# Two early feed-forward strides of a transformer block: four tile products replaced by seven quarter products, and a change of basis cut into tile pairs

**Trace summary.** One profiled execution on the slowest core, in us unless ns is written; L12 is line 12 of the kernel. 1 busy time (PEld: TensorE's weight loads), 2 busy tenths in 40 slices (PEclk: granted clock), 3 DMA queues, 4 the chain that ended last, 5 costly groups with the idle time before them and its releaser, 6 DMA issues.

```text
span 1429.1 us, 27546 instructions; the slowest of 8 cores (1423.3 to 1429.1 us)
## 1 busy us (share of the span) xinstructions
PE 1352.7 (95%) x9456; PEld 708.7 (50%) x9456; DVE 1070.8 (75%) x1532; ACT 682.6 (48%) x1061; POOL 342.9 (24%) x325
## 2 busy tenths in 40 slices
PE   4899999999999978999899999999999999999996
PEld 3566776676766643444334444444444444444432
DVE  5466657887788776754788888888888888888785
ACT  3677777777777736542223232323232323232456
POOL 2000000000000011102645324424523532532133
PEclk9999999999999999999999999999999999999998
DMA  8952101322321585503330331232133033035064
GB/s 149 188 117 61 61 31 47 118 86 87 113 94 71 90 192 174 191 20 60 59 59 6 55 60 20 40 60 35 25 60 49 12 59 60 1 60 118 18 219 177
DMA packets 46583, 114.29 MB, mean 80 GB/s; under 512 B 4177, under 2 KB 8401, under 8 KB 46417
## 3 DMA queue, kind: packets, MB, share of 16 engines
q0 software_dynamic: 31440, 69.51, 25.2%
q1 hardware_dynamic: 15010, 43.02, 9.1%
HBM read 129.59 MB, written 26.21 MB: 109 GB/s over the span
## 4 chain that ended last, share of the span: by engine, by line
PE 75%; DVE 6%; ACT 5%; DVEq 5%; issue 4%; DMA 3%; ACTq 2%; POOL 0%; SPq 0%; POOLq 0%
PE psB L1054 41%; PE psP L441 9%; PE psB L1007 8%; PE psP L483 5%; PE psP L622 4%; PE psZ L972 3%; DMA xt<-x_own 1%; PE psPt L413 1%; DVEq L1103 1%; DVE oacc L1576 1%; ACT eK L1754 1%; ACT sK L1755 1%; DVE st L1101 1%; DVE pk L1159 1%; DMA xt<-x_carry 1%
## 5 line engine op out<-in xcount | busy, mean ns | idle before, releaser
L1576 DVE TENSOR_TENSOR oacc<-oacc,psB 128x1024 f32<-128x1024 f32 x357 | 434.8, 1218 | 101.9 <-PE psB L1054 100.5
L1833 ACT ACTIVATE h<-psZ 128x1024 bf16<-128x1024 f32 x127 | 129.9, 1023 | 524.6 <-PE psZ L972 524.5
L1054 PE MATMUL psB<-wc,hs 128*128 128x512 bf16 x816 | 201.6, 380 | 1.1 <-DVE oacc L1576 1.1
L1054 PE MATMUL psB<-wc,h 128*128 128x512 bf16 x816 | 192.8, 379 | 1.9 <-DVE oacc L1576 1.9
L1007 PE MATMUL psB<-wc,h 128*128 128x512 bf16 x816 | 183.2, 379 | 3.0 <-ACT h L1835 1.8
L441 PE MATMUL psP<-xT,wk_bf 128*128 128x256 bf16 x1024 | 127.5, 277 | 5.8 <-DMA wk_bf<-wqkvT 3.8
L483 PE MATMUL psP<-wv_bf,xT 128*128 128x512 bf16 x512 | 130.1, 379 | 0.6 <-DVE ctx L1226 0.6
L1835 ACT ACTIVATE h<-psZ 128x1024 bf16<-128x1024 f32 x127 | 129.3, 1018 | 0.0
L1054 PEld LDWEIGHTS psB<-wc,h 128*128 128x128 bf16 x816 | 79.5, 98 | 99.0 <-issue 13.5
L1007 PEld LDWEIGHTS psB<-wc,h 128*128 128x128 bf16 x816 | 76.9, 98 | 98.2 <-issue 11.8
L1054 PEld LDWEIGHTS psB<-wc,hs 128*128 128x128 bf16 x816 | 75.1, 97 | 97.9 <-issue 34.9
(11 more groups left out here) (198 smaller groups left out, 2027.1 us busy)
## 6 DMA issues: line engine op xcount, KB each, us to landing
wc<-wcT POOLq DMA_DIRECT2D x32, 1024.0 KB, 14.6
xl<-x_own SPq DMA_DIRECT2D x16, 512.0 KB, 4.3
ao_dr<-ao SPq DMA_DIRECT2D x32, 256.0 KB, 2.2
ai<-ao_dr POOLq DMA_DIRECT2D x16, 512.0 KB, 5.9
xt<-x_own POOLq DMA_DIRECT2D x16, 512.0 KB, 5.3
x_dr<-xt POOLq DMA_DIRECT2D x16, 512.0 KB, 3.3
y_out<-oacc SPq DMA_DIRECT2D x15, 512.0 KB, 5.9
xl<-x_carry SPq DMA_DIRECT2D x14, 512.0 KB, 5.3
```

The costliest lines, as they stand in the source:

```text
L1054: m = t.matmul(psB[:, c:c + 512], lhs, rhs, start=(rg == 0 and P in ("P1", "P5", "P6", "P7")), stop=(rg == 3), skip_group_check=True)
L1576: v.tensor_tensor(q, q, AP(psB, (ph % 2) * 1024, [[2048, 128], [512, 2], [1, 512]]), op=ALU.add).then_inc(S["v_oa"], 1)
L1833: a.activation(hb[st % 3][:, b * 2048:b * 2048 + 1024], ps[:, 0:1024], AF.Gelu)
```

**Old kernel.**

- time, median of 3 runs: 1435.07 us (1434.3 to 1572.22)
- the profiled execution: 1430.8 us, span 1429.1 us on the slowest core
- TensorE (PE) busy: 1352.7 us, 95%
- VectorE (DVE) busy: 1070.8 us, 75%
- ScalarE (ACT) busy: 682.6 us, 48%
- GpSimd (POOL) busy: 342.9 us, 24%
- granted TensorE clock: 0.991 to 0.994 on the eight cores

**Computes.**

```python
def reference(...):
    x = L0_attn_x                                            # (4, 4096, 1024) f32
    # attention with random features, 16 heads, causal; layer norm before and after
    x = x + _layernorm(_L0_attn_ref(_layernorm(x), ...))
    # feed-forward
    x = x + _layernorm(_L0_ffn_ref(_layernorm(x), ...))
    return x

def _L0_ffn_ref(x, rail_maker, rail_up_proj, w_cproj):
    xr = x.reshape(b, t, 64, 16)
    y = jnp.einsum('btri,hrij->bthrj', xr, rail_maker)
    z = jnp.einsum('bthrj,hrkj->bthrk', y, rail_up_proj)
    h = jax.nn.gelu(z.reshape(b, t, -1), approximate=False)  # (b, t, 16384)
    return h @ w_cproj.T                                     # (16384 -> 1024)
```

**Modification.**

- `SEVEN` now holds for group 1 in blocks 2 and 3 too: strides 5 and 7 go by seven products. The set of sums of `wc` that group 1 uses is the one of group 2 (`t_set`), and GpSimd makes group 1's sums (`wsums(1)`) after it has sent the last residual tile out.
- The turn of a block's basis was one piece: for blocks 1, 2 and 3 at the end of group 1's stride (strides 3, 5, 7), for block 0 inside stride 9. It is now two pieces of tile pairs, at the third and fourth tile of the plain strides 3, 4, 6 and 8 (`TURN`). Where the next stride goes by seven products, its first sum `hs1` follows the second piece.
- In the strides that take roots, ScalarE's copy of the first turned tile stands ahead of the roots instead of behind them: the roots move from the last tile of a stride to the first tile of the next, behind `tl`.
- `hs1` and `hs2` lie elsewhere in memory. GpSimd waits for the two halves of `wc` one by one.

```diff
-SEVEN = [2 <= g < NG - 1 and (g, tb) != (2, 0) for g, tb in STR]
+SEVEN = [g == 1 and tb >= 2 or 2 <= g < NG - 1 and (g, tb) != (2, 0) for g, tb in STR]
-FIRST7 = SEVEN.index(True)
+def t_set(grp):
+    return grp % 2 if grp > 1 else 0
+TURN = ((1, 1), (0, 2), (0, 3), (2, 0))
...
                 if SEVEN[st]:
                     for i in range(7):
                         product(st, i, 0)
+                        if i == 0 and NA + 2 * st - 1 < NT:
+                            late_tl(NA + 2 * st - 1)
                         if i in (1, 4):
                             rails_batch(2 * st + 2 + i // 4)
                         product(st, i, 1)
...
+            def turn_pair(tile):
+                lo, hi = (tile - 2) * 1024, tile * 1024
+                v.drain()
+                for c in (hi, lo + 512):
+                    v.tensor_tensor(oacc[:, c:c + 512], oacc[:, hi + 512:hi + 1024], oacc[:, c:c + 512],
+                                    op=ALU.subtract)
...
                 if SEVEN[st]:
-                    if st == FIRST7:
-                        hsum1(st)
+                    if STR[st - 1] in TURN:
+                        v.drain()
                     gather(st, 0, 1, 1)
...
                     hsum4(st)
-                    if st == FIRST7:
-                        turn_basis(0)
                     gather(st, 3, 1, 0)
...
-                    if grp == 1 and tb and tt == 3:
-                        turn_basis(tb)
+                    if (grp, tb) in TURN and tt >= 2:
+                        turn_pair(tile)
+                    if (grp, tb) in TURN and tt == 3 and SEVEN[st + 1]:
+                        hsum1(st + 1)
...
                 if SEVEN[st]:
+                    if NA + 2 * st - 1 < NT:
+                        tl(NA + 2 * st - 1)
                     gelu(2 * st + 2)
...
-                    if tt == 3 and NA + 2 + T // 2 < NT:
-                        rstd3_two(NA + 2 + 2 * st)
+                    if tt == 0 and NA < NA + 2 * st < NT:
+                        rstd3_two(NA + 2 * st)
...
             def wsums(grp):
-                w, q, k = wcb[grp % 2], grp % 2, 16 * (grp - 2)
+                w, q, k = wcb[grp % 2], t_set(grp), 16 * (grp - 1)
                 after = BASE[STR.index((grp - 1, 1))] + 3
-                for hf in range(2):
-                    g.wait_ge(S["dwc%d%d" % (q, hf)], 16 * (grp // 2 + 1))
+                g.wait_ge(S["dwc%d0" % (grp % 2)], 16 * (grp // 2 + 1))
+                if grp == 2:
+                    g.wait_ge(S["p_cp"], BASE[STR.index((1, 3)) + 1])
...
                     else:
+                        if grp == 1 and c == 0:
+                            g.wait_ge(S["p_cp"], BASE[STR.index((1, 1)) + 1])
                         if grp == 2 and c == 0:
-                            g.wait_ge(S["p_cp"], BASE[FIRST7])
+                            st = STR.index((2, 0)) + 1
+                            g.wait_ge(S["p_cp"], BASE[st])
+                            g.wait_ge(S["v_S"], 4 * NSEVEN[st] + 1)
...
+            wsums(1)
```

More of the change, by code:

```diff
@@ L242, in build_nc @@
         railsM = sb("railsM", (128, 32 * 128), BF16)
+        with nc.sbuf_tensor("hs1", [128, 1024], BF16) as hs1, \
+             nc.sbuf_tensor("hs2", [128, 1024], BF16) as hs2:
+            pass
         omega_bf = sb("omega_bf", (128, 1024), BF16)
@@ L287, in build_nc @@
         ai = [sb("ai0", (128, DM), F32), sb("ai1", (128, DM), F32)]
-        with nc.sbuf_tensor("hs1", [128, 1024], BF16) as hs1, \
-             nc.sbuf_tensor("hs2", [128, 1024], BF16) as hs2:
-            pass
         lnt = [sb("lnt0", (128, DM), BF16), sb("lnt1", (128, DM), BF16)]
@@ L1016, in product @@
                 grp, u = STR[st][0], NSEVEN[st]
-                h, w, q = hb[st % 3], wcb[grp % 2], grp % 2
+                h, w, q = hb[st % 3], wcb[grp % 2], t_set(grp)
                 ph, P = BASE[st] + i, PHASES[i]
@@ L1027, in product @@
                         if first:
-                            t.wait_ge(S["g_t"], 16 * (grp - 2) + 4)
+                            t.wait_ge(S["g_t"], 16 * (grp - 1) + 4)
                         t.wait_ge(S["v_S"], 4 * u + 1)
@@ L1031, in product @@
                         if first:
-                            t.wait_ge(S["g_t"], 16 * (grp - 2) + 12)
+                            t.wait_ge(S["g_t"], 16 * (grp - 1) + 12)
                     elif P == "P7":
                         if first:
-                            t.wait_ge(S["g_t"], 16 * (grp - 2) + 16)
+                            t.wait_ge(S["g_t"], 16 * (grp - 1) + 16)
                         t.wait_ge(S["v_S"], 4 * u + 2)
@@ L2274, in wsums @@
                     elif j // 4 == 1:
+                        if c == 0:
+                            g.wait_ge(S["dwc%d1" % (grp % 2)], 16 * (grp // 2 + 1))
                         g.wait_ge(S["g_t"], k + c + 1)
```

**Estimate beforehand.** TensorE was taken to bound the kernel where the change acts. Gains of 3.4, 4 and 1 us less 4 us lost made about 4.4 us gained, so 1430.7 us, range 1427.5 to 1434.3 us.

**Outcome.** Slower: a run takes 1.2% more time than it did.

| | before | changed |
|---|---|---|
| time, median | 1434.83 us (5 runs) | 1452.01 us (5 runs) |
| ratio, with 95% interval | | 1.0115 (1.0099 to 1.0131) |
| the profiled execution | 1430.8 us, span 1429.1 us | 1452.31 us, span 1450.7 us |
| spans of the eight cores | 1423.3 to 1429.1 us | 1442.7 to 1450.7 us |
| granted TensorE clock | 0.991 to 0.994 | 0.983 to 0.988 |

What follows compares the result with a forecast made beforehand.

Steps and rivals of the forecast that it cites:

- GpSimd's added sums lie off the path, if they end before stride 5's fifth product: GpSimd's new sums of the weights for group 1 were given no cost, provided they ended before stride 5's fifth product.
- The roots: TensorE's four waits for ScalarE's copy of a turned tile, 4.4 us, should go with the copy first; 4 us gained.
- The strides by seven products: Strides 5 and 7 drop from 14.7 us plain to 13.0 us settled, 1.7 us each, 3.4 us gained.
- the passages: Entering strides 5 and 7, VectorE's 3.2 to 3.7 us exceeds the first product's 1.7 us; about 4 us lost together.
- Stride 9: At 17.1 us, 4.1 over a settled one; the turn leaves it but hs1 comes later, 1 us gained.
- The rival that was named: Group 2's weights and GpSimd's sums both late, VectorE behind in strides 3 to 5: near 1438 us; no chance given.

**Why the prediction was wrong.**

**The measured outcome.** The change made the kernel slower, 1452.01 us against 1434.83 us, ratio 1.0115 (1.0099 to 1.0131); the forecast was 1430.7 us. The main cause is one VectorE instruction. In stride 3, a piece of the basis change (128x512, both inputs in SBUF) that takes 0.68 us alone took 18.64 us, because GpSimd ran its sixteen new sums of the weights, 17.7 us without a gap, and VectorE's instruction did not end until 0.55 us behind the last of them. TensorE waited 19.2 us behind it for one of the two halves of `psB` in PSUM, and then ran 3.6 us at a granted clock of 0.50, the 1.2 GHz level, which cost 1.7 us more. Together that is nearly all that the stretch from stride 3 to stride 4 grew by, from 16.5 to 37.7 us. With the same sums started behind the wait for the last stores to land, and nothing else changed, the kernel took 1436.48 us, ratio 1.0031 (1.0017 to 1.0045).

**What makes the lockout.** The sums shut out a VectorE instruction with two inputs in SBUF when they follow the issue of a transfer on GpSimd with no gap, and have no gaps among themselves. With the store's issue given to SyncE the kernel took 1436.3 us, and no turn instruction took over 1.76 us. With a gap between any two sums and the issue left in place, it took 1436.44 us. With the sums behind the wait but one further issue put right before them, the lockout was back: an instruction of 18.56 to 18.62 us on each of the eight cores, and 1450.75 us in all. With the basis change moved so that it met the sums 1.9 us after their start, it was shut out as well, 16.5 us long and 1448.09 us in all: it isn't the moment at which the two meet. Over the traces of all these kernels, every core (24, in three kernels) on which the run of sums without gaps stood right behind an issue had a lockout, and no other core had one. What passes inside the chip stays open. Whether another instruction than an issue does the same, and how short a gap behind the issue is enough, was not tried.

The Trainium skill, SBUF — State Buffer, section "Who interferes with whom", says that a VectorE instruction with two SBUF inputs contends with a GpSimd instruction that reads SBUF, and that "Issue order, not op shape, decides who blocks". The traces agree that these two contend and that the held one waits in full. The order of the turn and the first sum did not decide it: by the starts in the profile the held instruction came 0.35 us before the first sum in the changed kernel (but 0.2 us behind the start of the store's issue), and 1.9 us after it with the turn moved, and both were held. Of the length of the block the same page's "Summary: rules for kernel authors" says that the second to issue waits until the first finishes; here VectorE was held through sixteen instructions in the one case and through one in the others, so the measurement decides.

An add with one input in PSUM isn't held: in the kernel before it took 1.22 us both beside GpSimd's sums and away from them.

**The step that failed: "GpSimd's added sums lie off the path, if they end before stride 5's fifth product".** The prediction put their cost at nothing, looking at the sums as something that TensorE waits for. They did end in time for that. What they hold up is VectorE, whose adds free the halves of `psB` that TensorE waits for, and that cost 19.2 us in one wait. The kernel before showed the contention, though not the lockout: beside its own sums a turn of the basis took 3.32 us for 2.36, `hs1` 1.26 us, and other sums of `h` 1.6 us for 0.69. The lockout could not be read from it, as there no run of sums stands right behind an issue. Even without the lockout this turned the balance. With the sums behind the landing, the pieces of the turn took 2.6 to 3.0 us for 1.29, and TensorE's wait for `hs1` in stride 5 was 3.9 us. With the sums cut to 2 columns (the group's true sums are left out in that run) that wait was 1.4 us and the kernel took 1430.62 us against 1433.9 us, ratio 0.9984 (0.9972 to 0.9996). From 1.0031 to 0.9984 is 0.5%, about 7 us between two runs of different calls; in the traces the median core's stretch from stride 0 to the start of stride 10 differs by 5 us (150.8 and 145.8 us).

**The roots, counted as 4 us gained.** The four waits for ScalarE's copy did go. But the 4.4 us were those of one core, the slowest of that execution; over the eight cores they were 1.3 to 4.7 us, median 3.0. And VectorE's norms now came behind later roots, and the input that is fetched behind them came later too: VectorE's longest wait for it rose from between 1.6 and 3.0 us to between 2.8 and 4.3 us on the eight cores. Its adds stand behind that wait, and TensorE's waits for them rose from about 1.0 to a median of 1.9 us, 3.6 us on the slowest core. The stretch from stride 0 to stride 3 became shorter by 1.1 us in the changed kernel and by 1.6 and 2.1 us in the two with delayed sums. The direction was right and the size two to four times too large.

**The strides by seven products, counted as 3.4 us gained and about 4 us lost at the passages.** Stride 5 took 15.2 us for 15.0 and stride 7 15.1 us for 14.7: nothing was gained, as the sum said. The waits for `hs1` in strides 5, 7 and 9 were 1.4, 1.8 and 1.8 us, inside or just below the 1.5 to 2.5 us that the prediction gave for a passage. Its terms, 1.22 us for the add, 1.18 for a pair of the turn and 0.7 to 1.26 for `hs1`, add up to 3.1 to 3.7 us and not to 3.2 to 3.7; less the 1.7 us of the first product that is 1.4 to 2.0 us, which fits better still. Stride 9 gained 2.0 us for the 1 us counted. Together, from stride 4 to the start of stride 10, the changed kernel was about 1.2 us shorter than the one before. There is luck in this: the lockout had pushed GpSimd's sums out of stride 5's way. With the sums behind the wait, so that they met it, the same stretch was 2.4 us longer than before (84.0 against 81.6 us).

**The rival that was named**, late weights of group 2 and VectorE behind in strides 3 to 5, had 1438 us. The weights played next to no part: in the changed kernel TensorE waited for them on one core of eight, for 1.3 us, and in the runs without the lockout for 0.8 us at most. VectorE falling behind was the right place, but was taken as a matter of how much work it has, and not of what it may read.

**In short:** with next to no cost of the sums the design is worth about 0.2% (0.9984), and their ordinary cost, the two engines taking turns, takes that back and brings it to 0.3% above the kernel before (1.0031); the lockout adds the rest up to 1.0115.

**What to carry to other kernels.**

Work given to GpSimd isn't free because GpSimd is idle: ask which VectorE instructions with two SBUF inputs run in its stretch, and price each, at first guess, at the other engine's instruction on top of its own (here 0.68 and 1.14 us make 1.82; 1.6 to 1.76 us was measured). Don't let a long run of GpSimd arithmetic follow a transfer's issue directly; a wait before it, or a gap between its instructions, or another engine's queue for the issue, took 14 us or more off here. Read a wait on all cores before counting it as a gain: one core's 4.4 us was a median of 3.0. And a VectorE row whose mean is far above that of its siblings of the same shape is read against GpSimd's timeline first.

**What the runs showed of the hardware.**

- A VectorE instruction with both inputs in SBUF waited through sixteen GpSimd sums, 17.7 us, while those ran at their full speed of 1.14 us each. Where no issue stood right before the sums, the engines took turns, and then each was slowed: sums that met VectorE to about 1.6 us for 1.14, turns of 128x512 to 1.6 to 1.76 us for 0.68.
- The lockout's length hardly varied, 18.64 to 18.67 us over the eight cores of one run, and the instruction ended 0.55 us behind the last sum on every core.
- A gap of 0.14 us between two sums was enough for VectorE to get in (the second turn instruction then took 2.07 us, on all eight cores).
- The lockout did not hold all of VectorE: its statistics of a tile, with one large input in SBUF, took 0.69 and 0.68 us during the same run of sums.
- VectorE's norm of a tile, a tensor-scalar operation with one large input, was held too where the engines took turns: 3.18 us for two beside the sums and 1.53 us for two without them.
